# Residuals of eight finished chunks loaded and summed in the first half, with six raw slots

## The edit

The raw slots go from eight to six. The residual sums get a ring of eight. Residuals of the first eight turns are loaded at pieces 12, 24, ... 96 and summed at pieces 20, 32, ... 104; later ones are loaded five pieces ahead of their finish and summed two ahead. The sum waits for a finished chunk only where the ring comes round. A store is issued seven pieces behind the finish and not nine.

```diff
--- before.py
+++ after.py
@@ -21,7 +21,7 @@
 TALL_PIECES = BLOCKS // QUAD
 PIECES = WIDE_PIECES + (CHUNKS - WIDE) * TALL_PIECES
 
-RAW_SLOTS, SPLIT_SLOTS = 8, 3
+RAW_SLOTS, SPLIT_SLOTS = 6, 3
 RING = 3
 
 
@@ -53,6 +53,12 @@
 FINISH.append((CHUNKS - 1, PIECES))
 FINISH_AT = {at: n for n, (_, at) in enumerate(FINISH)}
 TURN_OF = {c: n for n, (c, _) in enumerate(FINISH)}
+
+RES_RING = 8
+RES_LOAD_AT, RES_SUM_AT = {}, {}
+for _n, (_, _at) in enumerate(FINISH):
+    RES_LOAD_AT[12 + 12 * _n if _n < RES_RING else _at - 5] = _n
+    RES_SUM_AT[20 + 12 * _n if _n < RES_RING else _at - 2] = _n
 WARM_UP = 9
 
 
@@ -103,7 +109,7 @@
         x_sb = sb("x_sb", [P, RING, GROUP_MAX, F])
         h_full = sb("h_full", [P, RING, GROUP_MAX, F])
         res_sb = sb("res_sb", [P, 2, 2, SEG])
-        residual = sb("residual", [P, SEG])
+        residual = sb("residual", [P, RES_RING, SEG])
         finished = sb("finished", [P, 2, SEG])
         stats = sb("stats", [P, BLOCKS, 6])
         mean_var = sb("mean_var", [P, BLOCKS, 2])
@@ -180,12 +186,10 @@
                 if q:
                     for i, cols in parts(q):
                         load_piece(sp, q, i, cols)
-                if q in FINISH_AT:
-                    load_residual(FINISH_AT[q])
-                if q == PIECES - 8:
-                    load_residual(len(FINISH) - 1)
-                if q - 9 in FINISH_AT:
-                    store(FINISH_AT[q - 9])
+                if q in RES_LOAD_AT:
+                    load_residual(RES_LOAD_AT[q])
+                if q - RAW_SLOTS - 1 in FINISH_AT:
+                    store(FINISH_AT[q - RAW_SLOTS - 1])
             last = len(FINISH) - 1
             sp.wait_ge(finished_ready, last + 1)
             sp.dma_start(out[FINISH[last][0], :, 0:SEG // 2],
@@ -301,10 +305,10 @@
                                             ALU.subtract).then_inc(lo_ready, 1)
 
             def add_residual(n):
-                if n:
-                    dve.wait_ge(finished_ready, n)
+                if n >= RES_RING:
+                    dve.wait_ge(finished_ready, n - RES_RING + 1)
                 dve.wait_ge(res_landed[n % 2], 16 * (n // 2 + 1))
-                nc.vector.scalar_tensor_tensor(out=residual[:, :], in0=res_sb[:, n % 2, 1, :], scalar=ALPHA,
+                nc.vector.scalar_tensor_tensor(out=residual[:, n % RES_RING, :], in0=res_sb[:, n % 2, 1, :], scalar=ALPHA,
                                                in1=res_sb[:, n % 2, 0, :], op0=ALU.mult,
                                                op1=ALU.add).then_inc(residual_ready, 1)
 
@@ -316,7 +320,7 @@
                     if n >= 2:
                         dve.wait_ge(stored[n % 2], 16 * (n // 2))
                 nc.vector.scalar_tensor_tensor(out=finished[:, n % 2, cols], in0=acc[:, c % WIDE, cols],
-                                               scalar=1.0 - ALPHA, in1=residual[:, cols], op0=ALU.mult,
+                                               scalar=1.0 - ALPHA, in1=residual[:, n % RES_RING, cols], op0=ALU.mult,
                                                op1=ALU.add).then_inc(finished_ready, 1)
 
             statistics(0, 0, 1)
@@ -351,8 +355,8 @@
                         low_h(g)
                 if q in FINISH_AT:
                     finish(FINISH_AT[q], slice(0, SEG))
-                if q + 2 in FINISH_AT:
-                    add_residual(FINISH_AT[q + 2])
+                if q in RES_SUM_AT:
+                    add_residual(RES_SUM_AT[q])
             last = len(FINISH) - 1
             finish(last, slice(0, SEG // 2))
             finish(last, slice(SEG // 2, SEG))
```

## The computation

```python
def _layernorm(x, axis=-1, eps=1e-05):
    m = jnp.mean(x, axis=axis, keepdims=True)
    v = jnp.var(x, axis=axis, keepdims=True)
    return (x - m) / jnp.sqrt(v + eps)

h = jnp.maximum(_layernorm(x, axis=-1), 0.0)
x = x + (1.0 - 0.1) * (adj @ h) + 0.1 * L0_gnn_h
```

## Baseline

| | |
|---|---|
| time, median of 3 runs | 722.74 us (722.59 to 723.95) |
| profiled execution, time and span | 722.44 us, span 720.6 us |
| PE busy | 709.3 us (98%) |
| DVE busy, ACT busy | 624.6 us (87%), 518.3 us (72%) |
| POOL busy | 129.4 us (18%), all in the first half |
| DMA moved | 285.74 MB, mean 397 GB/s, 377 to 424 in the slices after the first |
| one residual load, one sum (L307) | 512 KB, 0.684 us |
| PEld before L390, waiting for a_lo, from 50 to 340 us | 6.6 us in 13 waits |

### Profiler output for the unedited kernel

One profiled execution on the slowest core, in us unless ns is written; L12 is line 12 of the kernel. 1 busy time (PEld: TensorE's weight loads), 2 busy tenths in 40 slices (PEclk: granted clock), 3 DMA queues, 4 the chain that ended last, 5 costly groups with the idle time before them and its releaser, 6 DMA issues.

```text
span 720.6 us, 7957 instructions
## 1 busy us (share of the span) xinstructions
PE 709.3 (98%) x3081; PEld 577.8 (80%) x3081; DVE 624.6 (87%) x449; ACT 518.3 (72%) x345; POOL 129.4 (18%) x78
## 2 busy tenths in 40 slices
PE   6999999999999999999999999999999999999998
PEld 3778888888888888888888888888888888888886
DVE  4888988889888898888998888988988889888885
ACT  4877887777887778777766767767677677676773
POOL 3144323444224443234000000000000000000000
PEclk8999999999999999999999999999999999999999
DMA  9999999999999999999999999999999999999980
GB/s 325 419 419 420 421 421 411 398 381 409 383 400 387 391 379 394 394 377 393 382 422 421 420 421 421 420 421 422 422 422 419 421 422 424 421 421 422 420 363 15
DMA packets 45686, 285.74 MB, mean 397 GB/s; under 512 B 5072, under 2 KB 5712, under 8 KB 13648
## 3 DMA queue, kind: packets, MB, share of 16 engines
q1 hardware_dynamic: 45072, 284.18, 96.9%
q10 hardware_dynamic: 576, 1.05, 0.5%
HBM read 281.02 MB, written 4.19 MB: 396 GB/s over the span
## 4 chain that ended last, share of the span: by engine, by line
PE 65%; POOL 16%; DVE 7%; ACT 5%; issue 5%; DMA 1%; ACTq 0%; POOLq 0%; DVEq 0%
PE acc L401 16%; PE acc L402 16%; PE acc L406 16%; PE acc L390 8%; DVE a_lo L299 6%; POOL rstd L210 6%; PE acc L379 5%; PE acc L385 5%; ACT a_hi L247 4%; POOL var_eps L206 4%; POOL minus_mean L208 4%; POOL shift L213 2%; DMA raw<-wide_dram 1%; DVE mean_var L282 1%; ACT h_full L225 1%
## 5 line engine op out<-in xcount | busy, mean ns | idle before, releaser
L299 DVE TENSOR_TENSOR a_lo<-raw,a_hi 128x2048 fp32r<-128x2048 f32 (+2 forms) x266 | 582.2, 2206 | 83.1 <-ACT a_hi L247 82.0
L247 ACT ACTIVATE a_hi<-raw 128x2048 fp32r<-128x2048 f32 (+2 forms) x262 | 485.9, 1868 | 138.1 <-PE acc L406 100.1
L401 PE MATMUL acc<-a_hi,h_hi 128*128 128x512 f32 x512 | 199.2, 389 | 0.0
L402 PE MATMUL acc<-a_hi,h_lo 128*128 128x512 f32 x512 | 199.2, 389 | 0.0
L379 PE MATMUL acc<-a_hi,h_hi 128*128 128x512 f32 x512 | 139.4, 394 | 5.1 <-ACT h_hi L233 2.5
L390 PE MATMUL acc<-a_lo,h_hi 128*128 128x512 f32 x512 | 139.5, 394 | 1.7 <-DVE a_lo L299 0.6
L385 PE MATMUL acc<-a_hi,h_lo 128*128 128x512 f32 x512 | 138.2, 392 | 0.0
L406 PE MATMUL acc<-a_lo,h_hi 128*128 128x512 f32 x512 | 136.8, 389 | 0.0
L379 PEld LDWEIGHTS acc<-a_hi,h_hi 128*128 128x128 f32 x512 | 96.4, 189 | 27.3 <-ACT h_hi L233 3.0
L390 PEld LDWEIGHTS acc<-a_lo,h_hi 128*128 128x128 f32 x512 | 94.9, 188 | 28.4 <-DVE a_lo L299 9.6
L385 PEld LDWEIGHTS acc<-a_hi,h_lo 128*128 128x128 f32 x512 | 97.2, 190 | 20.6
(11 more groups left out here) (13 smaller groups left out, 36.0 us busy)
## 6 DMA issues: line engine op xcount, KB each, us to landing
raw<-tall_dram SPq DMA_DIRECT2D x128, 1024.0 KB, 10.4
raw<-wide_dram SPq DMA_DIRECT2D x122, 1024.0 KB, 7.9
res_sb<-res_dram SPq DMA_DIRECT2D x16, 512.0 KB, 10.3
raw<-wide_dram SPq DMA_DIRECT2D x8, 512.0 KB, 9.1
x_sb<-x_dram SPq DMA_DIRECT2D x15, 256.0 KB, 8.0
out_dram<-finished SPq DMA_DIRECT2D x15, 256.0 KB, 10.3
raw<-wide_dram ACTq DMA_DIRECT2D x4, 256.0 KB, 5.3
raw<-wide_dram SPq DMA_DIRECT2D x4, 256.0 KB, 6.7
```

Source lines behind the costliest of these rows:

```text
L247: nc.scalar.activation(a_hi[:, q % SPLIT_SLOTS, cols], raw[:, q % RAW_SLOTS, cols], ACT.Copy).then_inc(hi_ready, 1)
L299: nc.vector.tensor_tensor(a_lo[:, q % SPLIT_SLOTS, cols], raw[:, q % RAW_SLOTS, cols], a_hi[:, q % SPLIT_SLOTS, cols].bitcast(fp32), ALU.s ...
L401: nc.tensor.matmul(bank, h_hi[:, k, :], a_hi[:, slot, cols], start=(k == 0), stop=False)
L402: nc.tensor.matmul(bank, h_lo[:, k, :], a_hi[:, slot, cols], start=False, stop=False)
```

## Timing with the edit

The edit saved 0.64% of the run time.

The kernel with the change takes 718.77 us (718.20 to 719.12, four runs) against 723.35 us (722.59 to 724.02, four runs) beside it: a ratio of 0.9936 with a 95% interval of 0.9919 to 0.9953. The profiled execution took 719.12 us, with a span of 717.3 us where it was 720.6.

A forecast was written before the change was run, and what follows sets the result against it. TensorE was taken to bound both halves, held back 0.38 us per group in the first by the GpSimd chain. Of 11 x 0.38 = 4.2 us at most it took 3.7, giving 719.0 us, range 717.5 to 723.3.

The forecast's parts named there:

- Where the time went: First half, pieces 37 to 117: 11 groups lose nothing, 4.2 us at most, taken as 3.7; second half gains nothing.
- How GpSimd gets in: First half: each GpSimd operation ends with a VectorE one; var_eps ending with a sum brings the chain 1.5 us earlier.
- The lead: First half: 1.5 us gained behind a sum covers the 0.38 us of three or four groups; one sum every third.
- Six slots: Raw loads: about 11.7 us remain for a load, which lands in 11.3, 12.1 at worst; tight, no stall expected.

## Afterwards

### Why the prediction was right, and where it was wrong

**The main cause.** The first half was bound by a chain over VectorE, GpSimd and ScalarE that took 22.14 us per group of eight pieces, 0.38 us more than TensorE's 21.76. GpSimd's four small operations waited for the ends of VectorE's splits of 2.2 us. A residual sum of 0.66 us right behind an aggregate (the VectorE operation that gives GpSimd its input, mean_var) lets the first of them, var_eps, end after 0.58 us and not 2.18. After that the chain no longer held TensorE back: its weight loads waited for a_lo 1.9 us in 4 waits from 50 to 340 us, where it was 6.6 us in 13. That operation alone, put into the kernel before at the same four places (eight slots, the residuals otherwise loaded and summed as before), gave 718.55 us beside 724.45 us for the kernel before (ratio 0.9918, interval 0.99 to 0.9937); the whole change gives 718.77. One operation would have been enough: with the change in full but only the sum at piece 32 behind an aggregate, the time was 718.56 us. With the change in full but the four sums four pieces later, the time was 726.82 us, no different from the kernel before beside it (725.75 us, ratio 1.0012 with an interval of 0.9992 to 1.0033).

**Where the time went: right.** The forecast was that nothing comes from the second half, as TensorE waited for no load in it, and that TensorE takes back 0.38 us in each of 11 groups, 4.2 us at most. TensorE has 796 matmuls in the 180 us from 180 to 360 us, 14 more than the 782 of before, and 664 against 663 in the 150 us from 540 us on. From the first var_eps after 60 us to the first finished chunk it took 368.1 - 61.27 = 306.8 us before and 364.8 - 62.04 = 302.8 us after, 4.1 us less. Predicted were 719.0 us, measured 718.77. That the two lie so close is in part luck: the prediction took its gain off a 722.7 us that was near the lowest of the kernel before, whose medians beside the experiments were 725.75 and 724.45 us. Against those the change is worth more than the 4.1 us of the pace; the rest is put down to the misses described under the spread, which is inferred.

**How GpSimd gets in: right in direction, incomplete.** The prediction took each operation of GpSimd to end with one of VectorE, and so the chain to get 2.2 - 0.7 = 1.5 us shorter behind a sum. In the profiled executions of before and after var_eps ends so in every group after 60 us, and behind the first sum the four operations took 7.16 us and not 8.75, 1.6 us less. It doesn't hold for all four operations: before, rstd ran from 264.89 to 267.93 us, 0.9 us past the end of the third split (about 267.0). By the Trainium skill, page "SBUF — State Buffer", section "Who interferes with whom", a VectorE instruction with two inputs in SBUF contends with a GpSimd instruction that reads SBUF. By its section "Summary: rules for kernel authors" the second of the two to issue is blocked until the first finishes. The trace agrees as to the block (0.58 us behind a sum, 2.18 behind a split), but it shows more: in some executions var_eps stayed blocked over a whole row of back-to-back operations, 8.79 or 9.39 us, and ended only with the last split of the row. There the measurement decides: the end of the first VectorE operation is not always enough.

**The lead: wrong.** The prediction said that a lead of 1.5 us is used up at 0.38 us per group, so that a sum every third group is needed. With only the sum at piece 32 left behind an aggregate, the kernel took 718.56 us, and the last two groups of the first half still came 21.76 us apart. In place of the wearing out the runs show a state that keeps itself up; the links are read from the trace of the change. A VectorE that is ahead must wait for TensorE's slots; its splits then have gaps of 0.2 to 0.4 us; GpSimd's minus_mean and rstd take 0.23 and 1.04 us in them in place of 2.1 and 3.0; and so the four operations take 4.85 us and not 8.75, and TensorE's time sets the period. Later sums lengthen the chain instead: in their groups the four operations took 7.56 us, still short enough. The forecast gain came out all the same, as one sum that works is enough and the others don't harm.

**Six slots: right, for the reason given, with a slip in the sum.** The prediction had 11.7 us for a load and expected the shorter queue to keep it within that; its terms, 16.3 less 1.92 and 2.29 us, give 12.1. Loads land in 7.9 us in the median (8.7 at most, 640 to 720 us) where they took 11.3. Six slots put into the kernel before alone, with its residual loads still in the second half, made ScalarE wait for loads 26 times, 21.1 us in all, with landings of up to 12.6 us (11.7 in the median from 640 to 720 us, so six slots by themselves do not shorten them); TensorE's pace stayed the same, and the time too (ratio 1.0006, interval 0.9981 to 1.003).

**The spread: not foreseen.** The kernel before took 722.35 to 729.17 us in 29 runs. A period in which var_eps stayed blocked over the whole row of splits (a miss) was 23.76 to 24.37 us long and not 22.14, so each costs 1.6 to 2.2 us; the times of the kernel before lie largely near 722.4, 724.2, 725.8, 727.5 and 729.1 us, steps of about that size. That these steps are such misses is inferred: misses were seen in the traces of two experiments, not in one of the kernel before. With the sums at four aggregates the times lie within 1 us (718.20 to 719.12 with the change), and no trace with the short period has a miss in it. With a single operation in the kernel before, 12 runs went from 718.09 to 729.99 us, and in a traced one of 728.43 us var_eps had missed at that very operation (9.39 us). Four places may so be four chances, but no trace shows a later one working after the first had missed, and the change with a single sum left was steady too, in only four runs (718.43 to 719.72 us). The prediction, which took every sum to work, had no term for misses.

### What to carry to other kernels

When a chain of small operations on GpSimd feeds the bottleneck, look at what VectorE does in the microseconds in which they ask for their operands: a row of long operations without a gap can cost more than the GpSimd work itself, and a short operation put first can be worth more than its own time. Whether a mere pause of VectorE there would do as well was not tried. Compare the period of such a chain with the bottleneck's own time for the same work; when the difference is small (here 0.38 of 22 us), a single push may tip the whole stage into the shorter period. Move an operation for the place it goes to, and test the place by itself before crediting the bytes that were moved with it.

### What the runs showed of the hardware

GpSimd's var_eps on 128x4 took 0.58 us behind a 0.66 us operation of VectorE, 2.18 us behind one of 2.2 us, and 8.79 us in some executions behind four of 2.2 us with no gap between them; once it started during a 0.66 us operation and still took 9.39 us, up to the end of the four behind it. Whether it ends with the first VectorE operation or with the last differs from run to run of one program; what decides it stays open. GpSimd operations that came into a gap of 0.2 to 0.4 us between splits took 0.23 us (minus_mean) and 1.04 us (rstd), the same as behind a miss, where no split was running any more, in place of 2.1 and 3.0 us.
